# A decoder block on one core: roots ahead of the decays, a third context buffer, and two changes of order

## The edit

Four things are moved. The context has three buffers in place of two, so that a load waits for the turns three batches back. The decays' sums come behind the key and value product of step 3. The first rotations come ahead of VectorE's copy of the seventh key stack, and TensorE turns the last stack between the first B turns and the first C turns. In the mixer, ScalarE takes the square roots of a body ahead of that body's decays, and the mean squares that they need are made one batch earlier (in bodies 2, 4 and 6).

```diff
-        CTX = [scr([KT, D]) for _ in range(2)]
+        CTX = [scr([KT, D]) for _ in range(3)]
...
-            SCALES = {3: 0, 5: 1, 7: 2}
+            SCALES = {2: 0, 4: 1, 6: 2}
+            ROOTS = {3: 0, 5: 1, 7: 2}
...
 def load_context(b):
-                    if b > 1:
+                    if b > 2:
                         for q in range(4):
-                            sp.wait_ge(ctx_turned[q], b - 1)
+                            sp.wait_ge(ctx_turned[q], b - 2)
...
 # ScalarE, a body of the mixer
                     ahead(b + 1, 1 - h)
+                    if b in ROOTS:
+                        roots(b)
+                        warm(ACT.Exp)
                     for c in range(CH):
                         make_decays(b + 1, 1 - h, c)
                     square_y(b)
...
-                ahead(0, 0)
+                save_btt(0, 0)
                 keep_stack(B - 1)
+                save_ctt(0, 0)
...
                     body(b, b % 2)
                     if b == B - 2:
                         first_part(0)
-                    if b in SCALES:
-                        roots(b)
-                        warm(ACT.Exp)
...
 # VectorE
-                    if 3 <= s < B + 2:
+                    if 3 <= s <= B:
                         keep_stack(s - 3)
...
                 rotate_b(0, 0)
                 rotate_c()
+                keep_stack(B - 2)
...
 # TensorE
                 for s in range(B + 2):
-                    if s == 3:
-                        sum_decays()
                     if s < B:
                         for q in range(4):
                             turn_ctx(s, q)
                     if 1 <= s <= B:
                         make_kv(s - 1)
+                    if s == 3:
+                        sum_decays()
...
                 turn_b(0, 0)
+                turn_stack(B - 1)
                 turn_c(0, 0)
                 for c in range(CH):
                     sum_seg(0, c)
-                turn_stack(B - 1)
```

More of the change, by code:

```diff
@@ L387, in build @@
             zeroed, eps_set, consts_cast = S_("zeroed"), S_("eps_set"), S_("consts_cast")
-            ctx_in = [S_("ctx_in0"), S_("ctx_in1")]
+            ctx_in = [S_(f"ctx_in{k}") for k in range(3)]
             xn_turned, xnT_saved = S_("xn_turned"), S_("xnT_saved")
@@ L468, in load_context @@
                     main = ctx_1024[b, 0:(KT - 1) * P, :].rearrange("(p j) d -> p j d", p=P)
-                    if b > 1:
+                    if b > 2:
                         for q in range(4):
-                            sp.wait_ge(ctx_turned[q], b - 1)
-                    sp.dma_start(CTX[b % 2][:, 0:KT - 1, :], main).then_inc(ctx_in[b % 2], 16)
-                    sp.dma_start(CTX[b % 2][0:TAIL, KT - 1, :], ctx_1024[b, (KT - 1) * P:S, :]).then_inc(ctx_in[b % 2], 16)
+                            sp.wait_ge(ctx_turned[q], b - 2)
+                    sp.dma_start(CTX[b % 3][:, 0:KT - 1, :], main).then_inc(ctx_in[b % 3], 16)
+                    sp.dma_start(CTX[b % 3][0:TAIL, KT - 1, :], ctx_1024[b, (KT - 1) * P:S, :]).then_inc(ctx_in[b % 3], 16)
                 small = [(hb[:, 0, :], row(dt_bias)), (hb[:, 1, :], row(A_log)), (hb[:, 2, :], row(D_skip))]
@@ L529, in _ @@
                 g(nc.gpsimd.memset(half_pi[:, :], float(np.pi / 2)))
-                for half in range(2):
-                    g(nc.gpsimd.memset(CTX[half][64:P, KT - 1, :], 0.0))
+                for k in range(3):
+                    g(nc.gpsimd.memset(CTX[k][64:P, KT - 1, :], 0.0))
                 for half in range(2):
@@ L758, in roots @@
                     warm(ACT.Sqrt)
-                    r = SCALES[b]
+                    r = ROOTS[b]
                     if r == 1:
@@ L1072, in turn_ctx @@
                     if q == 0:
-                        pe.wait_ge(ctx_in[b % 2], 32 * (b // 2 + 1))
+                        pe.wait_ge(ctx_in[b % 3], 32 * (b // 3 + 1))
                     after(pe, ctxT_saved[q], b)
@@ L1077, in turn_ctx @@
                     for t in range(CTX_TILES[q]):
-                        last = nc.tensor.transpose(bank(CTXB[q])[:, t * P:(t + 1) * P], CTX[b % 2][:, 4 * q + t, :], ident)
+                        last = nc.tensor.transpose(bank(CTXB[q])[:, t * P:(t + 1) * P], CTX[b % 3][:, 4 * q + t, :], ident)
                     last.then_inc(ctx_turned[q], 1)
```

## The computation

```python
def reference(x, ctx_1024, ...):
    x = x + mixer(layernorm(x))            # below
    x = x + xattn(layernorm(x), ctx_1024)  # 16 query heads, one key and value head of 8
    x = x + ffn(layernorm(x))              # top 2 of 8 experts, and a shared one
    return x

# mixer, 4 heads of 64, state of 64, x of [8, 256, 128]
zxbcdt = x @ W_in                          # z, xs, Bm, Cm, dt
dt = softplus(dt_raw + dt_bias)
decay = exp(-exp(A_log) * dt)
cos, sin = cos(dt * inv_freq), sin(dt * inv_freq)
for t in range(256):
    h = decay[t] * rotate(h, cos[t], sin[t]) + dt[t] * outer(Bm[t], xs[t])
    y[t] = h @ Cm[t]
y = (y + D_skip * xs) * silu(z)
y = y * rsqrt(mean(y * y) + 1e-5) * norm_weight
return y @ W_out

# xattn
q, k, v = x @ Wq + bq, ctx @ Wk + bk, ctx @ Wv + bv
return softmax(q @ k.T) @ v @ Wo + bo
```

## Baseline

| | before |
|---|---|
| median of 3 runs | 844.91 us (842.19 to 845.23) |
| profiled execution | 844.17 us, span 842.4 us |
| mean granted TensorE clock | 0.939 |
| TensorE matmuls busy | 779.9 us, 93% |
| VectorE | 683.2 us, 81% |
| ScalarE | 569.2 us, 68% |
| GpSimd | 141.6 us, 17% |

### Profiler output for the unedited kernel

The page is one execution under the profiler, slowest core; times in us unless marked ns, Lnnn a source line. Parts: engine busy times, 40 slices in busy tenths (PEclk is TensorE's granted clock), DMA queues, the critical chain, the costliest instruction groups (busy, mean ns, idle before and its releaser), DMA issues.

```text
span 842.4 us, 15954 instructions
## 1 busy us (share of the span) xinstructions
PE 779.9 (93%) x5892; PEld 321.0 (38%) x5892; DVE 683.2 (81%) x1386; ACT 569.2 (68%) x1140; POOL 141.6 (17%) x289
## 2 busy tenths in 40 slices
PE   4886996757999999999999999999999999999997
PEld 2554674631223333333333333333333333333546
DVE  5466794538899999999999999999999999655662
ACT  3745453544268888888888888888888888776230
POOL 2046837446310000000000000000000000000000
PEclk9988996885589999999999999999999999999998
DMA  6242000011010000000000000000000000000000
GB/s 183 79 161 45 1 2 1 1 26 44 16 40 15 2 19 10 7 19 1 17 18 2 16 18 2 15 14 6 15 2 18 15 2 2 3 1 1 14 12 26
DMA packets 20060, 18.70 MB, mean 22 GB/s; under 512 B 6920, under 2 KB 16272, under 8 KB 19984
## 3 DMA queue, kind: packets, MB, share of 16 engines
q1 hardware_dynamic: 19984, 17.70, 7.5%
HBM read 14.46 MB, written 2.62 MB: 20 GB/s over the span
## 4 chain that ended last, share of the span: by engine, by line
PE 74%; DVE 2%; POOL 1%; issue 0%; ACT 0%; DVEq 0%; POOLq 0%
PE PS L1942 24%; PE PS L1933 15%; PE PS L1922 14%; PE PS L1894 9%; PE PS L2032 3%; PE PS L2010 2%; PE PS L2012 2%; PE PS L1953 1%; DVE XS L1588 1%; PE PS L1882 1%; PE PS L1898 1%; PE PS L2022 1%; PE PS L1971 0%; PE PS L1989 0%; PE PS L1876 0%; POOL SCR L1844 0%
## 5 line engine op out<-in xcount | busy, mean ns | idle before, releaser
L1588 DVE TENSOR_REDUCE XS<-PS 128x1 f32<-128x512 f32 (+1 forms) x832 | 499.2, 662 | 25.7 <-PE PS L1894 23.8
L1518 ACT ACTIVATE Z<-PS 128x512 f32<-128x512 f32 x832 | 429.5, 603 | 81.4 <-PE PS L1933 79.0
L1894 PE MATMUL PS<-KSall,SCR 64*128 64x512 bf16 x768 | 262.3, 401 | 9.1 <-DMA SCR<-q_parts 6.5
L1922 PE MATMUL PS<-SCR,KSall 64*128 64x512 bf16 x832 | 233.2, 381 | 0.0
L1933 PE MATMUL PS<-SCR,XS 64*128 64x512 bf16 x832 | 230.6, 378 | 0.0
L1942 PE MATMUL PS<-Z,Vall 128*32 128x512 f32 x1664 | 221.6, 605 | 0.6 <-ACT Z L1518 0.6
L1922 PEld LDWEIGHTS PS<-SCR,KSall 64*128 64x128 bf16 x832 | 58.2, 94 | 169.6 <-ACT Z L1518 142.6
L1894 PEld LDWEIGHTS PS<-KSall,SCR 64*128 64x128 bf16 x768 | 57.9, 94 | 95.8 <-DVE XS L1588 66.7
L1933 PEld LDWEIGHTS PS<-SCR,XS 64*128 64x128 bf16 x832 | 59.9, 95 | 45.1 <-issue 0.4
L1829 POOL TENSOR_TENSOR ONall<-XS 128x32 f32<-128x32 f32 x64 | 13.3, 239 | 332.0 <-PE PS L1933 284.6
L1942 PEld LDWEIGHTS PS<-Z,Vall 128*32 128x32 f32 x1664 | 32.7, 108 | 48.9 <-ACT Z L1518 38.8
(11 more groups left out here) (254 smaller groups left out, 796.8 us busy)
## 6 DMA issues: line engine op xcount, KB each, us to landing
SCR<-in_ctx SPq DMA_DIRECT2D x8, 768.0 KB
SCR<-q_parts SPq DMA_DIRECT2D x64, 48.0 KB
q_parts<-SCR SPq DMA_DIRECT2D x36, 32.0 KB
X<-in_x SPq DMA_DIRECT2D x2, 512.0 KB, 5.1
SCR<-q_parts SPq DMA_DIRECT2D x32, 32.0 KB
out<-X SPq DMA_DIRECT2D x4, 256.0 KB, 2.3
SCR<-q_parts SPq DMA_DIRECT2D x32, 16.0 KB
SCR<-XS SPq DMA_DIRECT2D x32, 6.0 KB
```

Of the source, the lines that this page charges most:

```text
L1518: nc.scalar.activation(PB[(p * KT + kt) % PBUFS][:, j, :], bank(fill_bank(n)), ACT.Exp).then_inc(fill_taken, 1)
L1588: nc.vector.tensor_reduce(out, of, axis=AX.X, op=ALU.max, negate=True).then_inc(unit_taken, 1)
L1894: last = nc.tensor.matmul(bank(slot), Q[:, qt * P:(qt + 1) * P], K[:, s * 512:(s + 1) * 512], start=True, stop=True)
L1922: nc.tensor.matmul(bank(fill_bank(n)), KSall[rows, p // 2, kt * P:(kt + 1) * P], QS[p % QBUFS][rows, j // 2 * 512:(j // 2 + 1) * 512], sta ...
```

## Forecast, written ahead of the run

TensorE's waits for others in the first 190 us were taken as the bound, with savings reaching the end whole. 6 + 4.5 + 5 + 4.5 = 20 us off 844.9 gave 825 us, range 817 to 834.

## On the chip

Run time went down by 2.4%.

The changed kernel took 823.79 us (median of four runs, 822.33 to 827.40) against 845.07 us before (four runs, 842.19 to 846.25): a ratio of 0.9759, 95% interval 0.9719 to 0.9800. The forecast was 825 us with a range of 817 to 834. The profiled execution took 824.34 us, its span 822.5 us, with a mean granted TensorE clock of 0.952 (0.939 before).

The account below looks back on a forecast made before the run.

Parts of the forecast that it names:

- Context walk: Context stage: TensorE's waits for third load and steps of time go (5.1 us), matmuls behind may run faster: about 6 us.
- Passage into the mixer: Before the first products: 3.4 us go ahead of the first rotation, the last stack's turns fill a wait: about 4.5 us.
- First roots: Mixer: GpSimd waited 11.25 us for them; placed in ScalarE's wait ahead of the decays, they come an estimated 5 us earlier.
- Second roots: Mixer: they held the normalisation, for which TensorE waited 4.79 us; moving them gains 4.5 us more.
- Table loads ahead of the decays: Mixer, ScalarE: two loads may delay the decays by half a microsecond each, hidden by the wait ahead of the mixing.
- The opposing case: First 190 us: delayed decays and colliding context loads, no waits shortened as near-equal chains stand behind: about 850 us; slower 0.02.

## Afterwards

### Why the prediction was right, and where a step of it was off

- **The main cause.** The change shortened waits of TensorE in the 190 us ahead of attention, and the whole of it reached the end: the first stage shrank from 190.2 to 170.3 us, 15.0 us of it in TensorE's idle time and 4.9 us in its busy time at a higher granted clock (0.94 against 0.88), while attention and the experts took 652.2 us in both traces. The kernel went from 845.07 to 823.79 us (ratio 0.9759, 0.9719 to 0.9800) against a forecast of 825. Each of the three parts put back alone made the changed kernel slower: the roots 830.80 us, the context walk 831.40 us, the passage 834.17 us; in the traces of the last two, 3.2 us of that are a fallen clock in a stage that the part does not touch (below).
- **Context walk: forecast 6 us, measured 6.11.** The reason given was that two waits of TensorE, for the third batch's load and for the steps of time, go, and with them the slow matmuls that followed. That happened, but in other parts than it added up. The forecast was 5.1 us for the two waits (2.58 and 2.49) and about 1 for the clock. Counted from the first turns, the fifth batch's turns came 1.9 us later with the third buffer alone taken away, and 4.4 us later with the decays' sums alone put back. One term was too large and the other too small, so that the sum came within 0.1 us is in part luck. Removing the load's wait of 2.58 us gained less than its length, because TensorE then waited 0.65 us for ScalarE's copy; removing the sums' wait of 2.49 us gained more, because the thirteen turns behind it took 2.98 us in its presence and 1.58 us without it, and the product and the turns behind them were slow as well; a pause of 1.15 us that came up took a part of that back. The turns behind the load's wait had been fast before (1.64 us).
- **Passage into the mixer: forecast 4.5 us, net 4.2, by terms that cancel.** The forecast was 3.4 us, as VectorE's wait for the seventh key stack and its copy no longer stand ahead of the first rotation, and 0.92 us for the last stack's turns. The first B turns came only 1.88 us nearer to the seventh stack's turns. Taking the last stack out from ahead of the products gave 2.29 us, since a wait of 1.37 us for ScalarE's copy of that stack went with its turns, and a higher clock in the sums gave 0.7. In sum the first products came 5.47 us earlier relative to the fifth batch's turns, and the first body took 1.23 us longer (8.91 against 7.68), since GpSimd began its product for the next batch 3.21 us behind the first products, where it had been 0.52 us ahead of them, and TensorE waited 1.00 us for it. The forecast had named none of these, so that its number came out is luck. With the old order of the passage the first body was 7.86 us again.
- **First roots: forecast 5 us, measured 5.06.** (A body is TensorE's time from one batch's first products to those of the next, numbered from 0; ScalarE's square roots let GpSimd scale the mixer's output, and what GpSimd makes for the next batch comes behind that.) In body 4 GpSimd's scaling moved from 3.36 us behind the body's first products to 1.93 us ahead of them, 5.3 us, and the body shrank from 21.26 to 16.20 us, 4.0 us of it idle time and 1.0 us busy time. The argument that the roots decide through GpSimd held here: the wait of TensorE that ended last in the body was for GpSimd's product in both kernels, 12.73 us after the products before and 8.04 after them now, and with the roots put back behind their bodies the scaling started 3.36 us behind the products again and the body took 20.40 us. GpSimd does not decide everywhere: with the first two roots moved a whole body earlier, the table loads stood ahead of ScalarE's copy again, TensorE waited 3.05 us for that copy and not for GpSimd, and the kernel took the same time, 823.46 us. The one wait took the place of the other.
- **Second roots: forecast 4.5 us, measured 3.99, and this step was weaker than it looked.** It took TensorE's wait of 4.79 us for the normalised rows for the gain. That wait fell to 0.32 us, but a wait of 2.40 us for GpSimd's next product came up behind it, so TensorE's idle time in the body fell by 2.2 us only (4.92 to 2.72); the rest, 1.8 us, was busy time (12.08 to 10.29 us). The body took 13.01 us only because the granted clock stayed at 1.00, that is 2.4 GHz. In the kernel with the context walk as before it had the same wait, the clock fell to 0.79, and the body took 16.18 us, hardly less than the 17.00 us of the original. So about 3.2 of these 4 us hang on the clock and not on the wait that was named. The mechanism was right, and this term is the one that was mis-sized most: as idle time it was worth 2.2 us in place of 4.5.
- **Table loads ahead of the decays: forecast half a microsecond each, hidden by a wait.** Bodies 3 and 5 took 8.87 us with them, as much as bodies 1 and 2 without (8.87 and 8.88). Two loads, the root and both small activations went from 109.76 to 112.77 us, 3.0 us, in a wait that had been 2.67 us; the decays behind them began 0.77 us after the start of the last matmul that they need, where they had begun 0.42 us after it in the body before, so 0.35 us later. The Trainium skill, page "ScalarE: Activation LUTs", section "What ACT_TABLE_LOAD costs", gives about 1.28 us for the load and about 1.38 us for a drain, 2.66 us for every switch to a different set. The trace agrees on the load (1.28 us each); the activation behind it starts 1.29 us after the load's start, so the second half is not seen here and the measurement decides.
- **Why it did not end slower.** The opposing case was that chains of nearly equal length stand behind the waits. Some did, at 0.65 us, 1.00 us and 2.40 us, but each was shorter than the wait that it took over from. TensorE waited for no load in the changed walk, and the decays were held back by the 0.35 us above.

The parts put back alone cost 7.0, 7.6 and 10.4 us, 25 us in sum, against 21.3 us for all together, so they do not add up. The three traces show 6.7, 7.7 and 8.0 us, 22.4 in sum, against 19.9. Body 6 is in all three: it took 3.98, 3.17 and 3.29 us longer, 10.4 us, for a gain of 3.99 that the change has once. The 6.4 us too much are in part offset by body 0, body 4 and the work behind the mixer's last products, which were 4 us shorter in these three traces than the sum would have them. The other 1 us or so lies in runs without a trace. What each part is worth by itself is therefore read from its own stage, and not from these times.

### What to carry to other kernels

In this kernel a wait in front of TensorE was worth its own length less the next wait behind it, plus what the matmuls after it lost in clock: the wait of 2.50 us for the steps of time was worth 4.4 us, one of 2.70 us for a load 1.9 us. When a slow helper engine sits in the loop, ask when its input is ready, and then what else the producer holds up: with the square roots a body earlier GpSimd was waited for no more in the long bodies, and TensorE waited 3.05 us for ScalarE there. A forecast that comes out in sum can have terms that cancel, as two of the four stages had here; only the stage's own rows tell. Parts of a change that are put back one by one need their traces read stage by stage, as a stage that no edit touched can move by 3 us.

### What the runs showed of the hardware

Equal waits of TensorE did not give equal clocks. In body 6 of the mixer a wait of 2.38 to 2.40 us for GpSimd left the granted clock at 1.00 in the changed kernel (body 13.01 us) and with the sums alone put back (12.98 us), but it fell in the kernels with the context walk or the passage as before (0.79 each, 16.18 and 16.30 us) and in the one with two context buffers alone (0.79, 16.30 us). The wait of 3.9 us in body 4 was followed by slow matmuls in all of these. What decides in the case of 2.4 us stays open: the rows show the same work and the same wait, only at another time of the run, and each kernel has one trace. The Trainium skill, page "TensorE: Matmul & The Clock Gate", section "Part 1: The HAM clock gate", says that one kernel shows different numbers of slow matmuls at its start from run to run. The runs here agree in kind: the kernel with the context walk as before took 826.62 us in the run with a mean clock of 0.952, and 830.81 to 834.22 us in those at 0.949 to 0.941; the changed kernel took 822.33 us at 0.956 and 827.40 us at 0.946. So a fallen clock in body 6 may be a matter of the run and not of the edit, and no run here parts the two.
